# A ring of four transposed Q, pass one in pairs, denominators in four 32-column tiles, three partial sums per unit

### Which function is being tuned?

```python
xn = _layernorm(x, axis=-1)
x = x + attn(xn) + ffn(xn)                       # ffn: base MLP + top 2 of 8 experts

# attn
q, k = _apply_rope(q, sin, cos), _apply_rope(k, sin, cos)
scores = jnp.einsum('bkgqd,bkld->bkgql', qg, k) / D_K ** 0.5
probs = jax.nn.softmax(scores, axis=-1)
ctx = jnp.einsum('bkgql,bkle->bkgqe', probs, v)
... ctx @ W_out + b_out
```

### What does the change do?

- `QTs` is one ring of four transposed Q in place of two rings of two. T2 is gone: the negated maximum goes to a small tile `negm`, from there to DRAM (`md`), and from there as a row into the transposed Q (`send_max`, on the sync engine's queue).
- Pass one issues two products in every step, one PSUM pair per half of the keys, instead of four in every second step; the denominators are inverted after the fifth of VectorE's eight reductions, the context is normalised after the sixth.
- The denominators are made in four column tiles of 32 columns, 256 queries each, from three partial sums; GpSimd makes five adds per unit instead of six. VectorE transposes 256 columns instead of 512 and takes eight small reciprocals instead of one.
- The first two units' pass one is spread over the last 14 expert tiles instead of 16.

```diff
-TAIL = 16
+TAIL = 14
...
+            def send_max(it, lu):
+
+                v = lu + 2
+                sp.wait_ge(t_negm, at(it, v, 1, 1))
+                sp.dma_start(md[v % 2].rearrange("c p -> p c"), negm[:, v % 2, :, :].rearrange("p e t -> p (e t)"),
+                             allow_slow_non_contiguous=True).then_inc(t_ms[v % 2], 16)
+                sp.wait_ge(t_ms[v % 2], 16 * (v // 2 + 1) if it is None else it * 64 + 16 * (v // 2 + 1))
+                for e in range(2):
+                    row = e * ST + MCOL
+                    sp.dma_start(QTs[row:row + 1, v % 4, :].bitcast(F32),
+                                 md[v % 2, e * QT:(e + 1) * QT, :].rearrange("(o t) p -> o (t p)", o=1)).then_inc(t_mx[v % 2], 16)
...
                     sp.dma_start(cd[ds(at(it, lu, 1) * P, P), :], ctx_nrm[:, lu % 2, :]).then_inc(t_cst[lu % 2], 16)
+                    send_max(it, lu)
...
-                    for a, (first, kt) in enumerate([(0, 1), (2, 3), (None, 4), (None, 5), (None, 6), (None, 7)]):
+                    for a, (first, kt) in enumerate([(0, 1), (2, 3), (4, 5), (None, 6), (None, 7)]):
...
-                V.transpose(den_t, ps_misc).then_inc(t_dt, 1)
+                V.transpose(den_t[:, 0:QH // 2], ps_misc[:, 0:QH // 2]).then_inc(t_dt, 1)
                 dve.wait_ge(t_dt, at(it, lu, 1, 1))
-                V.reciprocal(rden_t[:, :], den_t[:, ::32]).then_inc(t_rd, 1)
-                dve.wait_ge(t_rd, at(it, lu, 1, 1))
+                for e in range(2):
+                    for half in range(2):
+                        for r in range(2):
+                            src, dst = 32 * (2 * e + half), 32 * (2 * e + r)
+                            V.reciprocal(rden_t[dst:dst + 32, 8 * half:8 * half + 8],
+                                         den_t[src:src + 32, 0:QH // 2:32]).then_inc(t_rd, 1)
+                dve.wait_ge(t_rd, at(it, lu, 8, 8))
...
-                    for qt in range(2):
-                        reduce(it, lu, qt, 0)
-                        reduce(it, lu, qt, 1)
-                    invert(it, lu)
-                    normalise(it, lu)
-                    for qt in range(2, 4):
-                        reduce(it, lu, qt, 0)
-                        reduce(it, lu, qt, 1)
+                    for kt in range(8):
+                        reduce(it, lu, kt)
+                        if kt == 4:
+                            invert(it, lu)
+                        if kt == 5:
+                            normalise(it, lu)
                     negmax(it, lu)
...
-                elif name == "T2":
-                    v = lu + 1
-                    pe.wait_ge(t_negm, at(it, v, 1, 1))
-                    for j in range(QT):
-                        last = tr(ps_misc[:, j * P:(j + 1) * P], q_nat[:, v % 4, j, :], ident)
                 elif name == "DEN":
-                    pe.wait_ge(t_add, at(it, lu, 6, 6))
-                    for a in range(2):
+                    pe.wait_ge(t_add, at(it, lu, 5, 5))
+                    u2 = (lu - 1) % 2
+                    for a, part in enumerate([acc[:, u2, 0, :, :], acc[:, u2, 1, :, :], acc_c[:, u2, :, :]]):
                         for e in range(2):
-                            last = mm(ps_misc[e * DV:(e + 1) * DV, :], ones[:, 0:DV], acc[:, (lu - 1) % 2, a, e, :],
-                                      start=a == 0, stop=a == 1)
+                            for half in range(2):
+                                row = 32 * (2 * e + half)
+                                last = mm(ps_misc[row:row + 32, 0:QH // 2], ones[:, 0:32],
+                                          part[:, e, half * (QH // 2):(half + 1) * (QH // 2)],
+                                          start=a == 0, stop=a == 2)
...
+            def fill_pair(it, lu, kt):
...
+                qt, kc = kt // 2, kt % 2
+                pe.wait_ge(t_red, at(it, lu + 2, 16, 2 * kt - 2))
+                for e in range(2):
+                    mm(ps_f[kc][:, e * 512:(e + 1) * 512], QTs[e * ST:(e + 1) * ST, (lu + 2) % 4, qt * P:(qt + 1) * P],
+                       KT[e * ST:(e + 1) * ST, g2, kc * 512:(kc + 1) * 512], start=True, stop=True).then_inc(t_p1, 1)
...
             def scores(it, lu, kt):
                 pe.wait_ge(t_e, at(it, lu, 8, kt + 2))
                 if kt == 0:
-                    pe.wait_ge(t_miscev, before_unit(it, lu))
+                    pe.wait_ge(t_mx[lu % 2], it * 128 + 32 * (lu // 2 + 1))
...
                         scores(it, lu, kt)
+                        fill_pair(it, lu, kt)
...
-                        if kt % 2 == 0:
-                            fill_all(it, lu, kt // 2)
```

More of the change, by code:

```diff
@@ L74, in build @@
         vd = nc.dram_tensor("vd", ((GROUPS // 2 + 1) * L, 2 * DV), F32, kind="Internal").ap()
+        md = nc.dram_tensor("md", (2, 2 * QT, P), F32, kind="Internal").ap()
         cd = nc.dram_tensor("cd", ((UNITS + 1) * P, QH), F32, kind="Internal").ap()
@@ L114, in build @@
         KT = KT4[:, 0, :, :]
+        acc_c = KT_raw[:, 1, :, :].rearrange("p u (h q) -> p u h q", h=2)
         QT_raw, QTs = sb_both("QT", [P, 4, QH])
-        QT1 = QTs[:, 0:2, :]
-        QT2 = QTs[:, 2:4, :]
         base_gu_w = KT4[:, :, :, :].rearrange("p a b c -> p (a b c)")
@@ L153, in build @@
         mpart = sb("mpart", [P, 2, QT * 2 * 2])
+        negm = sb("negm", [P, 2, 2, QT])
         den_t = xT[:, :, :].rearrange("p r c -> p (r c)")
@@ L213, in build @@
         t_p1, t_red, t_negm = sem("t_pass1_in_psum"), sem("t_pass1_reduced"), sem("t_negmax_ready")
+        t_ms = [sem(f"t_negmax_stored{i}") for i in range(2)]
+        t_mx = [sem(f"t_negmax_in_row{i}") for i in range(2)]
         t_s, t_e, t_pv = sem("t_scores_in_psum"), sem("t_exp_done"), sem("t_pv_done")
@@ L227, in build @@
         o_st = [sem(f"o_stored{i}") for i in range(2)]
-        PRO = [(-3, "T1"), (-3, "K0"), (-3, "K1"), (-2, "T1"), (-1, "T1"), (-1, "T2")]
-        SLOT = {"K0": 0, "K1": 0, "T1": 1, "DEN": 3, "T2": 5}
+        PRO = [(-3, "T1"), (-3, "K0"), (-3, "K1"), (-2, "T1"), (-1, "T1")]
+        SLOT = {"K0": 0, "K1": 0, "T1": 1, "DEN": 3}
         BODY = []
@@ L236, in build @@
             k = {0: ["K0"], 1: ["K1"]}.get(lu % 4, [])
-            BODY += [(lu, n) for n in sorted(["T1", "T2", "DEN"] + k, key=lambda n: SLOT[n])]
+            BODY += [(lu, n) for n in sorted(["T1", "DEN"] + k, key=lambda n: SLOT[n])]
         def misc_index(it, lu, name):
@@ L250, in before_unit @@
                 return it * len(BODY) + len(PRO)
-            return misc_index(it, lu - 1, "T2") + 1
+            return misc_index(it, lu - 1, "T1") + 1
         def misc_of(lu, slot):
@@ L379, in _ @@
             load_k(0, 1)
+            def send_max(it, lu):
[8 more added lines that the diff above has]
+                                 md[v % 2, e * QT:(e + 1) * QT, :].rearrange("(o t) p -> o (t p)", o=1)).then_inc(t_mx[v % 2], 16)
+            send_max(None, -2)
             for n in (NF - 4, NF - 3, NF - 2, NF - 1):
@@ L383, in _ @@
                 sp.wait_ge(f_ys[h], YS_ALL[h])
+            send_max(None, -1)
             sp.dma_start(wo, w_out.rearrange("(c p) d -> p c d", p=P)).then_inc(o_w, 16)
@@ L401, in _ @@
                 sp.dma_start(y_pick_rows[:, ds(it * (8 * D), 8 * D)], y_stage).then_inc(o_pick, 16)
+            for h in range(2):
+                sp.wait_ge(t_mx[h], 32 * (UNITS // 2 + 1))
             xo = x.rearrange("b (t p) d -> (b t) p d", p=P)
@@ L512, in _ @@
             nc.gpsimd.memset(acc[:, 1, :, :, :], 1.0).then_inc(t_set, 1)
-            pool.sem_inc(t_add, 6)
+            nc.gpsimd.memset(acc_c[:, 1, :, :], 1.0).then_inc(t_set, 1)
+            pool.sem_inc(t_add, 5)
             for h in range(2):
@@ L523, in _ @@
                             nc.gpsimd.tensor_copy(pos_now[:, s::2], pos[:, s, ds(it * 4, 4)]).then_inc(o_now, 1)
-                    for a, (first, kt) in enumerate([(0, 1), (2, 3), (None, 4), (None, 5), (None, 6), (None, 7)]):
+                    for a, (first, kt) in enumerate([(0, 1), (2, 3), (4, 5), (None, 6), (None, 7)]):
                         pool.wait_ge(t_e, at(it, lu, 8, kt + 3))
-                        o = acc[:, u2, a % 2, :, :]
+                        o = acc_c[:, u2, :, :] if a == 2 else acc[:, u2, a % 3, :, :]
                         if first is None:
-                            pool.wait_ge(t_add, at(it, lu, 6, 6 + a - 1))
+                            pool.wait_ge(t_add, at(it, lu, 5, 5 + a - 2))
                             nc.gpsimd.tensor_tensor(o, o, probs[:, kt, :, :], ALU.add).then_inc(t_add, 1)
@@ L669, in ev_misc @@
                 if name == "T1":
-                    dst = QT1[:, (lu + 3) % 2, :]
-                elif name == "T2":
-                    dst = QT2[:, (lu + 1) % 2, :]
+                    dst = QTs[:, (lu + 3) % 4, :]
                 else:
@@ L677, in ev_misc @@
                 nc.scalar.activation(dst, ps_misc, ACT.Copy).then_inc(t_miscev, 1)
-            ADDS = [1, 1, 2, 2, 3, 4, 5, 6]
```

(41 more changed lines are left out.)

### What does the profiler show before the change?

How to read it: one execution, slowest core, us unless ns; L and a number is a source line. 1 busy time by engine, 2 the same in 40 slices (tenths; PEclk the granted TensorE clock), 3 DMA queues, 4 the chain that set the end, 5 groups by cost and what they waited for, 6 DMA issues and landing times.

```text
span 1057.8 us, 17367 instructions
## 1 busy us (share of the span) xinstructions
PE 952.7 (90%) x4894; PEld 526.4 (50%) x4895; DVE 700.5 (66%) x986; ACT 454.9 (43%) x650; POOL 672.0 (64%) x372
## 2 busy tenths in 40 slices
PE   4775697999989999999999999999999999998776
PEld 3554586778877777333333333333333333332666
DVE  5848764455536665576766676766767676777887
ACT  2541122222223222556555565656565555655221
POOL 2539168134530001688988898989889898988643
PEclk9988899899989999999999999999999999999888
DMA  6898435133351112321203110222112221114665
GB/s 213 227 270 287 150 130 184 55 109 109 121 155 43 40 41 55 90 71 36 70 27 100 45 60 30 64 87 58 49 35 69 76 64 30 60 46 118 184 189 155
DMA packets 140912, 105.82 MB, mean 100 GB/s; under 512 B 36672, under 2 KB 130880, under 8 KB 140352
## 3 DMA queue, kind: packets, MB, share of 16 engines
q1 hardware_dynamic: 124768, 75.52, 24.6%
q10 hardware_dynamic: 11360, 15.08, 4.2%
q0 software_dynamic: 4736, 14.68, 4.2%
HBM read 57.28 MB, written 41.94 MB: 94 GB/s over the span
## 4 chain that ended last, share of the span: by engine, by line
PE 66%; DVE 10%; issue 7%; DMA 7%; POOL 4%; ACT 3%; SPq 2%; ACTq 0%; POOLq 0%; DVEq 0%
PE ps L1256 21%; PE ps_s L1248 8%; PE ps_f L1239 8%; PE ps L1133 7%; PE ps_f L1112 6%; PE ps L1213 5%; POOL xd L486 3%; ACT big L704 3%; PE ps_s L1112 3%; DMA wrk<-yd 2%; PE ps L1208 2%; PE ps L1203 2%; DMA xt_in<-xd 2%; DMA kd<-wrk 2%; PE ps_f L1119 2%
## 5 line engine op out<-in xcount | busy, mean ns | idle before, releaser
L947 DVE TENSOR_REDUCE mpart<-ps_f 128x2 f32<-128x1024 f32 x256 | 301.8, 1219 | 143.0 <-PE ps_f L1239 121.6
L704 ACT ACTIVATE big<-ps_s 128x1024 f32<-128x1024 f32 x256 | 262.2, 1024 | 188.5 <-PE ps_s L1248 188.3
L529 POOL TENSOR_TENSOR big<-big 128x1024 f32<-128x1024 f32 x128 | 299.1, 2376 | 0.6
L1256 PE MATMUL ps<-big,mid 128*64 128x512 f32 x1032 | 278.3, 618 | 0.8 <-DVE wrk L813 0.6
L539 POOL TENSOR_TENSOR big<-big 128x1024 f32<-128x1024 f32 x64 | 151.2, 2363 | 64.0 <-ACT big L704 64.0
L1248 PE MATMUL ps_s<-QT_r,KT_r 64*128 64x512 f32 x512 | 117.2, 449 | 8.1 <-ACT big L704 8.1
L1239 PE MATMUL ps_f<-KT_r,QT_r 64*128 64x512 f32 x512 | 95.8, 445 | 2.9 <-DVE mpart L947 2.9
L1239 PEld LDWEIGHTS ps_f<-KT_r,QT_r 64*128 64x128 f32 x512 | 39.1, 184 | 107.7 <-DVE mpart L947 69.5
L1256 PEld LDWEIGHTS ps<-big,mid 128*64 128x64 f32 x1032 | 51.0, 134 | 77.6 <-issue 75.8
L1248 PEld LDWEIGHTS ps_s<-QT_r,KT_r 64*128 64x128 f32 x512 | 49.0, 184 | 80.3 <-issue 75.5
L1112 PE MATMUL ps_f<-big_r,xT_hi 128*128 x232 | 76.8, 412 | 0.0
(11 more groups left out here) (161 smaller groups left out, 1426.8 us busy)
## 6 DMA issues: line engine op xcount, KB each, us to landing
mid<-qd SPq DMA_DIRECT2D x36, 256.0 KB, 2.9
cd<-big SPq DMA_DIRECT2D x33, 256.0 KB, 2.1
qd<-wrk SPq DMA_DIRECT2D x16, 512.0 KB, 3.3
big<-cd SPq DMA_DIRECT2D x16, 512.0 KB, 5.7
yd<-wrk SPq DMA_DIRECT2D x55, 128.0 KB, 1.7
mid<-kd SPq DMA_DIRECT2D x20, 256.0 KB, 4.0
xt_in<-xd SPq DMA_DIRECT2D x39, 128.0 KB, 2.1
big<-L_ffn_expert_gate_up ACTq DMA_DIRECT2D x4, 1024.0 KB, 8.6
```

What stands on the lines that cost most here:

```text
L529: nc.gpsimd.tensor_tensor(o, o, probs[:, kt, :, :], ALU.add).then_inc(t_add, 1)
L704: nc.scalar.activation(probs[:, kt, :, :], ps_s[:, :].rearrange("p (h q) -> p h q", h=2), ACT.Exp, scale=SCALE).then_inc(t_e, 1)
L947: V.tensor_reduce(mpart[:, lu % 2, 4 * qt + 2 * e:4 * qt + 2 * e + 2], ps_f[e][:, :].rearrange("p (c k) -> p c k", c=2), AX.X, ALU.max).th ...
L1256: last = mm(ps_ctx[e * DV:(e + 1) * DV, :], v_nat[:, g2, kt, :], probs[:, kt, e, :], start=start, stop=stop)
```

### How fast was the old version?

| | us |
|---|---|
| median of 3 runs | 1060.38 (1059.96 to 1061.63) |
| the profiled execution: time | 1059.72 |
| the profiled execution: span | 1057.8 |
| TensorE matmuls busy | 952.7 |
| VectorE busy | 700.5 |
| GpSimd busy | 672.0 |
| ScalarE busy | 454.9 |

### Did it help?

Change in run time: +4.0%.

The changed kernel takes 1103.39 us (median of 4 runs, 1101.76 to 1105.45) against 1060.64: 1.0403 times the time before, 95% interval 1.038 to 1.0427. It is 43 us slower where 30 us less were forecast. The profiled execution has a span of 1099.9 us.

The account below looks back on a forecast made before the run. TensorE was taken to set the pace in the 32 attention units. 0.59 + 0.45 - 0.25 + 0.15 = 0.94 us a unit, times 32 about 30 us less: 1030 us, range 1014 to 1052 us.

Parts of the forecast that it names:

- the eight reciprocals: VectorE, each unit of the attention stage: eight small reciprocals claimed to fit into its slack; no time added for them.
- The second transposition: TensorE, each attention unit: the second transposition of Q goes away, saving 0.59 us from its start to the next scores.
- six rounds of four column tiles: Denominators, each unit: 24 instructions of 256 columns at 0.23 us a round, about 1.36 us against 1.81, 0.45 us less.
- the forecast's way to the other side: Denominators: only two column tiles run at a time, twelve rounds, 2.7 us; about 1073 us in all; chance of slower 0.18.
- splitting pass one: Pass one, each unit: eight pairs instead of four groups of four, taken to cost 0.25 us in all beside the scores.
- even spacing: Pass one, each unit: even spacing lets VectorE keep up, put at 0.15 us won.
- The round trip of the maximum through DRAM: Negated maximum, store plus load: estimated 6 to 9 us, with almost a whole unit before its scores; adds nothing to the path.

### Why was the prediction wrong?

The main cause of the slower time is one line that the forecast called harmless: the eight reciprocals of 32x8 elements. They were said to "fit into VectorE's slack". VectorE was indeed busy for only 109 of 150 us, but the slack was not where they stand. Each takes 0.19 us, and the eight 1.77 us from start to end instead of 0.25, in one block with two transpositions between two reductions; pass one has two buffers, and so TensorE waited for VectorE twice in every ordinary unit (one without a transposition of keys), 0.77 and 0.18 us. With one reciprocal in place of the eight the kernel took 1068.9 instead of 1103.4 us, 34.5 us of the 73 that lie between the forecast and the time measured, and an ordinary unit 15.75 instead of 17.13 us. With the same eight moved one reduction earlier the unit was 16.5 to 16.6 us: their place in the row of reductions counts beside their length. (The total of that run, 1102.4 us, did not show it, since its turns of the loop grew by as much.) The step that failed was to weigh an engine's work by its share of busy time, and not by which reduction frees the buffer that TensorE asks for next.

TensorE's own terms held. The second transposition, 0.59 us, is gone; the denominators take 1.44 us, near the 1.36 us of six rounds of four column tiles and far from the 2.7 us of the forecast's way to the other side (only two at a time), which did not come to pass. With one reciprocal an ordinary unit is 0.87 us shorter than before the change, 15.75 against 16.62 us; 0.94 had been forecast. The two smaller terms, 0.25 us lost by splitting pass one and 0.15 us won by its even spacing, no run took apart; the 0.87 us leave -0.09 us for both together.

The round trip of the maximum through DRAM was sized at 6 to 9 us; in the changed kernel its store alone takes 8.8 to 12.0 us, from its issue to that of the loads that wait for it. That it adds nothing to the path was right for the ordinary unit: with and without the store it is 15.74 us. It was wrong for the edges, which the forecast, 32 times one unit, did not look at. The sync engine's queue is in order, and behind the last round trip, whose rows are not used, stand the loads of the output stage:

```profile
1000.26 0.38 SPq L388 DMA_DIRECT2D md<-negm  x1
1011.36 0.54 SPq L393 DMA_DIRECT2D QT_r<-md  x2
1012.26 0.56 SPq L420 DMA_DIRECT2D big<-big  x1
1013.19 1.98 SPq L439 DMA_DIRECT2D big<-cd  x2
```

This is that queue at the end of the changed kernel: the context's loads go out at 1013.19, 13 us behind the store. TensorE stands for 24.2 us before the first product of the output stage, 8.4 us before the change, and this is nearly all of the 16 us that the end lost. With one reciprocal and the copy of expert rows issued early, taking the store away brought the time from 1059.4 to 1040.8 us; in the profiled executions 10.4 of 15.4 us came from the end. Issuing that copy early and nothing else gained nothing, 1105.2 us: the context's loads still stood behind the round trip, and the turns of the loop grew.

The third part is the turn of the loop, where the eight units of its body start again, which the sum left out: three times in the kernel TensorE stops without a wait in the program. In a turn of the changed kernel:

```profile
709.52 0.50 PE L1272 MATMUL ps_s<-QT_r,KT_r 64*128 64x512 f32 x2 [2.52 <-issue]
...
712.36 1.07 PE L1280 MATMUL ps<-big,mid 128*64 128x512 f32 x2 [1.11 <-issue]
```

The longer loop body is loaded anew there: from 560 to 990 us the instruction queue moved 27 packets after the change and none before it. Even with one reciprocal and no store a turn costs 5.3 us over a unit of its kind (one with a transposition of keys), 1.4 before: three times 3.9, about 12 us, of the size of what still lies between the 1040.8 us of that kernel and the 1030 us forecast. With 16 of its 24 denominator products left out as well, the 27 packets and TensorE's stops were gone, and a turn cost 2.0 to 3.5 us. How much of a long turn is the loading and how much the store that it runs into was not taken apart in the kernel as changed.

### What carries over to other kernels?

Work that moves to an engine with idle time has to be placed, not only counted: look for the buffer that the engine frees next and for whoever waits for it, and price small operations by a row of their own size. A term multiplied by the number of units says nothing of the first, the last and the loop's turn; ask what stands in the same in-order queue behind a new transfer, and whether a round trip made for a next unit is also made where there is none. A longer unrolled loop body can cost time by being loaded, which shows as idle time of the engine that no wait explains.

### What did the runs show of the hardware?

- A reciprocal of 32x8 elements took 0.19 us and one of 128x16 took 0.25 us: four times the lanes and twice the elements of a lane cost 0.06 us more. The Trainium skill, "VectorE: DVE Perf Modes", section on the TRN2 errata, says that many small tiles pay a fixed latency each; these rows agree.
- A store of 1,024 elements of four bytes took 8.8 to 12.0 us from its issue to that of the loads that wait for it, while a load of 256 KB in 1,024 rows landed in 4.1 us in the same kernel.
- The instruction queue moved 18 packets before the change, 45 after it, in every kernel with the longer TensorE body, and 17 once 16 of the 24 denominator products per unit were gone. 0.74 MB in 45 packets are 16 KB each, and 27 more over three rounds of the loop are 9 each, some 148 KB. They come spread over the whole round, and TensorE stood for them at the turn alone. The Trainium skill, "Advanced Engine Details and Errata", section "ISA Cache", gives TensorE 128 KB in lines of 16 KB, and the size of these packets fits it. That the threshold lies just there no run here shows.
- In the kernel with the inversion moved ahead, one of TensorE's stops at the turn lasted 6.00 us and ended with the store of the four-byte elements, and without that store all turns were alike, 21.4 to 21.7 us. The traces bear out that the store slows the loading: with one reciprocal and the early copy, the instruction packets in the loop took up to 3.7 us each, and 0.9 to 1.7 us with the store left out as well. But the packet that falls into the 6.00 us had landed 4.7 us before TensorE went on; what held it for the rest stays open.
